# Dilated attention: projection and attention in one block, the row of maxima on ScalarE's queue, later keys zeroed on GpSimd

### What is the reference?

```python
SEGMENTS = ((128, 1), (256, 2), (512, 4))
qx, kx, vx = jnp.split(x @ c_attn_w + c_attn_b, 3, axis=-1)
q = (qx @ q_w + q_b) ... * D ** -0.5 ; k = (kx @ k_w + k_b) ... ; v = (vx @ v_w + v_b) ...
# in each branch, on the gathered positions:
scores = jnp.where(causal, q @ k.T, finfo.min)
m = scores.max(-1); p = jnp.exp(scores - m); s = p.sum(-1)
o = p @ v / s ; lse = m + log(s)
# the branches are merged by exp(lse - max lse), then
x = layernorm(x + y @ o_w + o_b)
```

### What was edited?

The projection's block is merged into the attention's: q and k parts of batches 0 to 2 and the values of batch 0 are projected ahead of the maxima of batch 0, those of batch 3 and the values of batch 1 among them. Values are made one batch further ahead. The parts lie in the space of x, which is therefore loaded later. ScalarE issues the transfer of the row of maxima. The mask product ahead of the scores is gone: GpSimd sets the later keys of each exponent tile to zero before the weighted product, which now comes four steps later, with six exponent tiles. The maxima of the next batch are spread over 20 steps, not 22.

```diff
-PROBS = 5
-WEIGH_LATER = 3
+PROBS = 6
+WEIGH_LATER = 4
-MAX_STEPS = 22
+MAX_STEPS = 20
-FIRST_BRANCHES_AT, KEEP_FIRST_AT, LAST_BRANCH_AT = MAX_STEPS, MAX_STEPS + 1, MAX_STEPS + 2
-VALUES_AT = {18: 0, 20: 1}
+FIRST_BRANCHES_AT, KEEP_FIRST_AT, LAST_BRANCH_AT, SEND_ROW_AT = MAX_STEPS, MAX_STEPS + 1, MAX_STEPS + 2, MAX_STEPS + 4
+MAXIMA_EACH = 4
+VALUES_AT = {19: 0, 21: 1}
...
+        parts = k["x"][:, :, :].bitcast(F16)
+        hi, lo = parts[:, 0:2 * QK_TILES, :], parts[:, 2 * QK_TILES:4 * QK_TILES, :]
+        product = score + u_bank[0:1]
...
         @block.sync
+            store(0)
+            wait_stored(0)
+            stacks.load(sp, 0)
+            store(1)
+            wait_stored(1)
+            stacks.load(sp, 1)
+            sp.wait_ge(ones_set, TILES)
+            sp.wait_ge(v_kept.sem, v_kept.at(0, TILES))
+            values.store(sp, 0)
+            store(2)
+            values.load(sp, 0)
+            store(3)
+            wait_stored(2)
+            wait_stored(3)
+            sp.wait_ge(v_kept.sem, v_kept.at(1, TILES))
+            values.store(sp, 1)
+            sp.wait_ge(m_best.sem, m_best.at(0, 2))
+            sp.dma_start(k["x"][:, :, :], w["x"]).then_inc(x_loaded, 16)
+            values.load(sp, 1)
             stacks.load(sp, 2)
-            sp.dma_start(k["x"][:, :, :], w["x"]).then_inc(x_loaded, 16)
-            for i in range(B):
-                sp.wait_ge(m_best.sem, m_best.at(i, 2))
-                sp.dma_start(stacks.q[i % 3][MAX_ROW:ROWS, :, :], mt[:, :]).then_inc(m_row[i % 2].sem, 16)
...
         @block.gpsimd
+            def past_only(s):
+                part = probs[:, s % PROBS, :, :]
+                pool.wait_ge(exp_done.sem, s + 1)
+                pool.affine_select(out=part, in_=part, compare_op=ALU.is_ge, fill=0.0, base=0, pattern=[[0, 4], [1, P]],
+                                   channel_multiplier=-1).then_inc(exp_kept.sem, 1)
...
         scores(s), TensorE
+                if s == 0:
+                    pe.wait_ge(lo_ready.sem, lo_ready.at(B - 1, QK_TILES))
-                pe.matmul(bank[:, :], k["ident16"][:, :], k["causal_t"][:, :], start=True, stop=False, skip_group_check=True)
                 for m in range(4):
                     last = pe.matmul(bank[:, m * P:(m + 1) * P], stacks.kk[i % 3][0:ROWS, h, c], stacks.q[i % 3][0:ROWS, h, c],
-                                     start=False, stop=True, skip_group_check=True)
+                                     start=True, stop=True, skip_group_check=True)
         weighted(s), TensorE
-                pe.wait_ge(exp_done.sem, s + 1)
+                pe.wait_ge(exp_kept.sem, s + 1)
...
+            for i in range(B - 1):
+                for j in range(QK_TILES):
+                    project_in(i, j)
+                if i < 2:
+                    value(0, i)
             for half in range(3):
                 stacks.wait_edges(pe, half)
-            stacks.wait_loaded(pe, 0)
             pe.wait_ge(mx_set, 1)
             for u in range(UNITS):
+                if u % MAXIMA_EACH == 0:
+                    turn = u // MAXIMA_EACH
+                    if turn < QK_TILES:
+                        project_in(B - 1, turn)
+                    elif turn < QK_TILES + 2:
+                        value(1, turn - QK_TILES)
+                if u == 0:
+                    stacks.wait_loaded(pe, 0)
                 maximum(0, u)
...
         @block.scalar
+            def send_row(i):
+                act.wait_ge(m_best.sem, m_best.at(i, 2))
+                act.dma_start(stacks.q[i % 3][MAX_ROW:ROWS, :, :], mt[:, :]).then_inc(m_row[i % 2].sem, 16)
+            for i in range(B):
+                if i >= 2:
+                    act.wait_ge(stored[i % 2].sem, stored[i % 2].at(i // 2, 0))
+                for j in range(QK_TILES):
+                    act.wait_ge(product_done.sem, product_done.at(i, j + 1))
+                    act.activation(hi[:, i % 2 * QK_TILES + j, :], product[j][:, :], ACT.Identity,
+                                   bias=bias[:, j:j + 1]).then_inc(hi_ready.sem, 1)
             keep_first(0)
+            send_row(0)
...
+                if i < B and u == SEND_ROW_AT:
+                    send_row(i)
         @block.vector
             for u in range(UNITS):
+                if u % MAXIMA_EACH == 0:
+                    turn = u // MAXIMA_EACH
+                    if turn < QK_TILES:
+                        low(B - 1, turn)
+                    elif turn < QK_TILES + 2:
+                        keep_values(1, turn - QK_TILES)
                 maximum(0, u)
```

More of the change, by code:

```diff
@@ L523 @@
 ADD_AT = {quad_step(3, 7): 0, quad_step(3, 9): 1}
+BIAS_AT, SETTLE_AT = quad_step(1, 0), quad_step(3, 10)
 APPLY_AT = quad_step(3, 12)
@@ L526 @@
 KEEP_X_AT = {quad_step(3, 14): 0, quad_step(3, 16): 1}
-FIRST_BRANCHES_AT, KEEP_FIRST_AT, LAST_BRANCH_AT = MAX_STEPS, MAX_STEPS + 1, MAX_STEPS + 2
-VALUES_AT = {18: 0, 20: 1}
-KEEP_VALUES_AT = {19: 0, 21: 1}
+FIRST_BRANCHES_AT, KEEP_FIRST_AT, LAST_BRANCH_AT, SEND_ROW_AT = MAX_STEPS, MAX_STEPS + 1, MAX_STEPS + 2, MAX_STEPS + 4
+QK_TILES = 2 * KD
+MAXIMA_EACH = 4
+VALUES_AT = {19: 0, 21: 1}
+KEEP_VALUES_AT = {20: 0, 22: 1}
 LAST_STEP = (B - 1) * UNITS + max(KEEP_X_AT)
@@ L543, in max_units, with dilated_attention @@
     return [(i, n) for n in range(UNITS * u // MAX_STEPS, UNITS * (u + 1) // MAX_STEPS)]
-def dilated_attention(nc, k, w, stacks, values, wv, bv, wo, bo):
+def dilated_attention(nc, k, w, q_dram, k_dram, stacks, values):
     with Stage(nc) as ctx:
@@ L556, in ps @@
             return ctx.enter_context(nc.psum_tensor(f"a_{name}", [P, SEQ], F32))
+        wq, wk, wv, wo, bias, bv, bo = (k[n] for n in ("wq0", "wk0", "wv0", "wo0", "qk_bias0", "v_bias0", "o_bias0"))
+        parts = k["x"][:, :, :].bitcast(F16)
+        hi, lo = parts[:, 0:2 * QK_TILES, :], parts[:, 2 * QK_TILES:4 * QK_TILES, :]
         mx = sb("mx", [P, MAX_SLOTS, H], F16)
-        mrow = sb("mrow", [H, 2, SEQ])
+        mrow = sb("mrow", [H, SEQ])
         mt = sb("mt", [H, SEQ], F16)
@@ L579, in dilated_attention @@
         biased = sig("biased", 1)
+        exp_kept = sig("exp_kept", UNITS)
         x_loaded, ctx_loaded = ctx.semaphore("a_x_loaded"), ctx.semaphore("a_ctx_loaded")
@@ L582, in dilated_attention @@
         v_done, v_kept = sig("v_done", 2), sig("v_kept", TILES)
+        product_done, hi_ready, lo_ready = (sig(n, QK_TILES) for n in ("product_done", "hi_ready", "lo_ready"))
+        stored = [sig(f"stored{n}", 16 * 2 * QK_TILES) for n in range(2)]
+        ones_set = ctx.semaphore("a_ones_set")
+        product = score + u_bank[0:1]
         block = ctx.enter_context(nc.Block())
@@ L586, in _, with store @@
         def _(sp):
-            stacks.load(sp, 2)
-            sp.dma_start(k["x"][:, :, :], w["x"]).then_inc(x_loaded, 16)
-            for i in range(B):
-                sp.wait_ge(m_best.sem, m_best.at(i, 2))
-                sp.dma_start(stacks.q[i % 3][MAX_ROW:ROWS, :, :], mt[:, :]).then_inc(m_row[i % 2].sem, 16)
-                if i == 1:
-                    sp.wait_ge(t_done.sem, t_done.at(0, UNITS))
+            def store(i):
+                for j in range(QK_TILES):
+                    dst, n = (q_dram if j < KD else k_dram), i % 2 * QK_TILES + j
+                    rows = slice((j % KD) * P, (j % KD + 1) * P)
+                    sp.wait_ge(hi_ready.sem, hi_ready.at(i, j + 1))
+                    sp.dma_start(dst[0, rows, batch_cols(i)], hi[:, n, :]).then_inc(stored[i % 2].sem, 16)
+                    sp.wait_ge(lo_ready.sem, lo_ready.at(i, j + 1))
+                    sp.dma_start(dst[1, rows, batch_cols(i)], lo[:, n, :]).then_inc(stored[i % 2].sem, 16)
@@ new lines, in wait_stored @@
+            def wait_stored(i):
+                sp.wait_ge(stored[i % 2].sem, stored[i % 2].at(i // 2 + 1, 0))
+            for half in (0, 1, 2):
+                stacks.set_edges(sp, k["edges"], half)
+            store(0)
[7 more added lines that the diff above has]
+            values.store(sp, 0)
@@ new lines, in _ @@
+            store(2)
[8 more added lines that the diff above has]
+            values.load(sp, 1)
+            stacks.load(sp, 2)
+            for b in range(1, B):
+                sp.wait_ge(m_best.sem, m_best.at(b, 2))
+                if b + 1 < B:
+                    sp.wait_ge(v_kept.sem, v_kept.at(b + 1, TILES))
+                    values.store(sp, b + 1)
+                sp.wait_ge(t_done.sem, t_done.at(b - 1, UNITS))
+                if b == 1:
@@ L594, in _ @@
                     stacks.load(sp, 3)
-                if i == 2:
-                    sp.wait_ge(t_done.sem, t_done.at(1, UNITS))
+                if b == 2:
                     sp.dma_start(k["ctxT"][:, :, :], w["ctxT"]).then_inc(ctx_loaded, 16)
[L598 to L603, removed]
+                if b + 1 < B:
+                    sp.wait_ge(exp_read.sem, exp_read.at(b - 1, UNITS))
+                    values.load(sp, b + 1)
@@ L607, in _, with bias, project_in @@
         def _(pool):
```

(72 more changed lines are left out.)

### Where does the old version spend its time?

One profiled execution on the slowest core, in us unless ns is written; L12 is line 12 of the kernel. 1 busy time (PEld: TensorE's weight loads), 2 busy tenths in 40 slices (PEclk: granted clock), 3 DMA queues, 4 the chain that ended last, 5 costly groups with the idle time before them and its releaser, 6 DMA issues. The chain is left out here.

```text
span 1808.6 us, 28472 instructions
## 1 busy us (share of the span) xinstructions
PE 1447.9 (80%) x9526; PEld 840.1 (46%) x9527; DVE 876.9 (48%) x2030; ACT 568.8 (31%) x1128; POOL 270.6 (15%) x236
## 2 busy tenths in 40 slices
PE   7188988769994059999983657998989969999997
PEld 4055655435553048787752442333424224444544
DVE  3064533224335634454459557675757143636353
ACT  2013333411113323333331311354545622212221
POOL 0020000000006723333127310000000010000000
PEclk9669888979995579999986766798989989999999
DMA  6953331020405734444233056204140040000000
GB/s 149 197 94 81 33 112 65 1 94 12 157 1 185 259 110 137 140 143 139 65 123 115 25 59 108 85 8 53 15 45 1 1 189 1 12 0 12 0 12 12
DMA packets 78545, 137.82 MB, mean 76 GB/s; under 512 B 9219, under 2 KB 57340, under 8 KB 77180
## 3 DMA queue, kind: packets, MB, share of 16 engines
q1 hardware_dynamic: 69628, 123.04, 26.9%
q0 software_dynamic: 3072, 8.39, 1.4%
q10 hardware_dynamic: 5760, 5.25, 0.8%
HBM read 94.06 MB, written 42.21 MB: 75 GB/s over the span
## 5 line engine op out<-in xcount | busy, mean ns | idle before, releaser
L2386 DVE CUSTOM_DVE_ANT_0 c_masked<-c_bank,c_masks 128x512 f32<-128x512 f32 x256 | 165.7, 690 | 75.2 <-PE c_bank L2262 74.4
L2362 ACT ACTIVATE c_probs<-c_score 128x512 f32<-128x512 f32 x256 | 145.5, 602 | 110.1 <-PE c_score L2291 103.2
L1575 PE MATMUL e_h<-e_xh,m_wh 128*128 128x128 f16 x640 | 128.8, 225 | 0.1
L1575 PE MATMUL e_h<-e_xl,m_wh 128*128 128x128 f16 x640 | 126.3, 221 | 0.0
L1575 PE MATMUL e_h<-e_xh,m_wl 128*128 128x128 f16 x640 | 126.1, 221 | 0.0
L813 DVE TENSOR_REDUCE a_mx<-a_max 128x4 f16<-128x512 f32 (+2 forms) x192 | 81.1, 465 | 91.2 <-PE a_max L629 90.7
L2262 PE MATMUL c_bank<-c_ks,c_qs 65*128 65x512 f16 x256 | 112.8, 446 | 7.5 <-PEq L47 5.6
L1627 ACT ACTIVATE e_hf<-e_h,e_b_in 128x128 f32<-128x128 f32 x320 | 91.5, 369 | 74.5 <-PE e_h L1575 74.3
L2579 DVE CAST f_high<-f_hf 128x512 bf16<-128x512 f32 x96 | 44.4, 463 | 144.7 <-ACT f_hf L2560 143.7
L789 ACT ACTIVATE a_probs<-a_score 128x512 f32<-128x512 f32 x112 | 66.9, 597 | 141.8 <-PE a_score L660 141.8
L2290 PE MATMUL c_score<-c_masks,ident 128*128 128x512 f16 x256 | 100.6, 393 | 12.0 <-DMA c_ks<-k_parts 11.4
(11 more groups left out here) (368 smaller groups left out, 2948.3 us busy)
## 6 DMA issues: line engine op xcount, KB each, us to landing
g_raw<-in_moe_w SPq DMA_DIRECT2D x32, 512.0 KB, 4.4
e_raw<-in_ffn_w SPq DMA_DIRECT2D x32, 352.0 KB, 3.4
ffn_high<-e_raw_high SPq DMA_DIRECT2D x32, 176.0 KB, 1.9
ffn_low<-e_raw_low SPq DMA_DIRECT2D x32, 176.0 KB, 2.0
f_wl<-ffn_low SPq DMA_DIRECT2D x1, 5632.0 KB, 23.1
x_slots<-x_zeros SPq DMA_DIRECT2D x1, 5120.0 KB, 16.4
e_xt<-x_slots SPq DMA_DIRECT2D x40, 128.0 KB, 2.0
y_slots<-e_y ACTq DMA_DIRECT2D x40, 128.0 KB
```

What stands on the lines that cost most here:

```text
L1575: last = pe.matmul(hb[half * GROUPS + g][:, n * P:(n + 1) * P], weights(ws, base + (c * HID + hc * P), P), xs[:, half, c * P:(c + 1) * P], ...
L2362: act.activation(probs[:, n % 2, h, :], score[p % SCORE_BANKS][:, :], ACT.Exp).then_inc(exp_done.sem, 1)
L2386: dve.tensor_tensor_reduce(masked[:, u % 2, :], banks[u % MAX_BANKS][:, :], mask_q[:, t, :], 1.0, MASKED, ALU.add, ALU.max, mx[:, t, h:h + ...
```

### How long did it take before?

| what | value |
| --- | --- |
| median of 3 runs | 1810.17 us (1810.07 to 1810.32) |
| profiled execution: own time, span | 1810.44 us, 1808.6 us |
| mean granted clock | 0.864 |
| TensorE busy | 1447.9 us (80%) |
| VectorE busy | 876.9 us (48%) |
| ScalarE busy | 568.8 us (31%) |
| GpSimd busy | 270.6 us (15%) |
| DMA | 137.82 MB, mean 76 GB/s |

### Faster or slower?

New time over old: 0.971, so faster.

| kernel | median | runs | ratio to the kernel before, 95% interval |
| --- | --- | --- | --- |
| before, beside these runs | 1810.24 us | 1810.07 to 1812.24 (4) | |
| changed | 1759.3 us | 1752.74 to 1761.26 (4) | 0.971 (0.9683 to 0.9736) |

The change makes the kernel 51 us faster. The prediction was 1738 us with a range of 1718 to 1768 us: the time lies inside it, with about 70% of the forecast gain of 72 us. The profiled execution took 1761.26 us, its span 1759.5 us, its mean granted clock 0.866 (before 0.864).

What follows compares the result with a forecast made beforehand. The prediction took TensorE to bound the attention block. Its terms, 25 + 16 + 14 + 20 = 75 us, less a little for new waits, gave 1738 us, range 1718 to 1768 us.

Steps and rivals of the forecast that it cites:

- Step 1: Attention scores: removing the 512-column mask product, 112 members of 0.22 us each, takes 25 us off TensorE's path.
- Step 2: After waits for the row of maxima: three stretches of about 10 us near half clock, at full clock, give back 14 us.
- 3 us that the forecast had taken off: Whole kernel: a little taken off the summed gain of 75 us for new waits.
- Step 3: Start of each later batch: of TensorE's 19 us of waits for the row of maxima, 16 us go.
- Step 4: Ahead of attention: maxima start at 52 to 58 us, about 34 us earlier; net gain 20 us.
- Step 5: Attention steps: GpSimd's 112 selections over 128x512, 0.63 us each against steps of about 1.5 us, stay off the path.
- The slower side that was named: GpSimd's fp32 selection takes 2.5 us, GpSimd becomes the rate (280 us, not 229), kernel about 1841 us; chance of slower 0.04.

### Why was the prediction right on the whole and wrong on the clock?

**The main cause.** The 51 us come from the rest of the change, the merged block and the earlier row of maxima above all, and not from the product taken away. With the mask product put back into the changed kernel, and all else kept, it took 1759.6 us against 1759.3 us: what the 112 products cost, the clock that they kept up paid for. Taking them away alone in the kernel before, with the zeroing on GpSimd, made it no faster but slightly slower, 1819.7 us against 1811.1 us (ratio 1.0033, interval 1.0006 to 1.0061). The row sent earlier on ScalarE's queue was worth 17 us alone (1792.2 us against 1808.8 us), and in the changed kernel the first exponent comes 22.5 us earlier.

**Step 1, the product gives 25 us (112 x 0.22 us): the product itself was sized rightly, its effect on the end was not.** The forecast took the mask product ahead of each unit's scores as a plain cost. At full clock the steps of batch 3 come every 0.90 us with it and every 0.68 us without it. But after the clock fell at 282 us the steps without it came every 1.13 us, more than the 0.90 us with it. First the kernel before, then the changed one, from their timelines:

```profile
322.65 0.38 PE L656 MATMUL a_score<-causal_t,ident 128*128 128x512 f16 x1
...
323.55 0.39 PE L656 MATMUL a_score<-causal_t,ident 128*128 128x512 f16 x1
```

```profile
261.21 0.40 PE L636 MATMUL a_score<-a_qs,a_ks 66*128 66x128 f16 x4
...
261.90 0.40 PE L636 MATMUL a_score<-a_qs,a_ks 66*128 66x128 f16 x4
262.23 0.42 PE L649 MATMUL a_u<-a_probs,a_ve 128*32 128x128 f32 x8
262.58 0.40 PE L636 MATMUL a_score<-a_qs,a_ks 66*128 66x128 f16 x4
...
281.44 0.66 PE L689 MATMUL a_misc<-ident,x 128*128 128x128 f32 x4 [2.35 <-ACT x L376]
...
287.98 0.61 PE L636 MATMUL a_score<-a_qs,a_ks 66*128 66x128 f16 x4
288.52 0.66 PE L649 MATMUL a_u<-a_probs,a_ve 128*32 128x128 f32 x8
289.11 0.61 PE L636 MATMUL a_score<-a_qs,a_ks 66*128 66x128 f16 x4
```

From 261.90 to 262.58 us a step takes 0.68 us, from 287.98 to 289.11 us it takes 1.13 us, with the same work.

**Step 2, three stretches at low clock go and give back 14 us: this is the step that failed, with its sign.** The forecast took the time at 1.2 GHz as a fixed tail of about 10 us behind each wait for the row, and let it go with the wait. Its length depends on what TensorE does behind the wait. Time at the low level between the first scores and the next stage rose from 61 to 87 us instead of falling by 28 us. After the same wait of 2.94 us the kernel with the product was at full clock within 4 us, and the one without was still at 0.50 after 43 us. In batch 0 this held in every trace: the four kernels with the product there were back at full clock after 4 to 5 us, the three without it after 45 to 48 us. With the product put back in batch 0 alone, the changed kernel fell to 1749.1 us (1746.8 to 1753.6), 10 us faster with 28 products more. A rough estimate puts the step's error at half of the 26 us too many and half of the 28 us that did not go, 13 + 14 = 27 us. The forecast missed by 21 us. The difference is about what lay on the other side: 3 us that the forecast had taken off, 2.5 us more from the front and 2.2 us behind the attention, less a halt of TensorE of 2.4 us that no term had. So the time is inside the range because the range left room for an error of this size, not because the clock was foreseen.

The mask product is not all that decides. Late in batch 3, after the same wait of 2.35 us and with the same steps without the product, the clock was low for 16 us in the changed kernel, for 7 us in the one with the product in batch 0 only, and for about 3 us in the one that held the load of x back. Why these differ stays open.

The Trainium skill, "TensorE: Matmul & The Clock Gate", section "What's actually happening", says that the throttled state is the default and that activity releases it. The traces agree in direction: in batch 0 more work in a step released it in 4 to 5 us. They also show that the busy time of the profile can't be used as that activity: the low clock stood through 28.00 busy us of 28, and through 43.00 of 43.

**Step 3, 16 us of waits for the row: right.** The forecast's 19 us of waits held the 2.9 us of batch 0, which did not go; at the starts of batches 1 to 3 it was 6.73 + 5.20 + 4.48 = 16.4 us, and they became 0.46 and 0.42 us and none that the trace shows for batch 3. Two of them in the kernel before:

```profile
242.80 0.61 PE L656 MATMUL a_score<-causal_t,ident 128*128 128x512 f16 x1 [5.20 <-DMA a_qs<-a_mt]
...
306.94 0.61 PE L656 MATMUL a_score<-causal_t,ident 128*128 128x512 f16 x1 [4.48 <-DMA a_qs<-a_mt]
```

It needed more than ScalarE's queue. With that queue and the maxima spread over 20 steps alone, the kernel before took 1792.2 us (ratio 0.9897), and 6.5 us of waits stayed, 2.6 us of them for the values themselves and the others while the values' loads filled the DMA engines. In the merged block the values are made a batch ahead; that this is what removed the rest fits the traces, but was not run by itself.

**Step 4, the front, 20 us net: right, with one part missed.** The maxima began at 51.8 us (forecast 52 to 58), and the first exponent 22.5 us earlier. The missed part is the row of batch 0, which is issued in the same instant as the 2 MB load of x and took 7.5 us to land, where it had taken 2.1 us; the first scores waited 8.5 us. When the load of x was held until that row had landed, the wait was 3.1 us and the first scores came 5 us earlier, and the clock stayed low for 46 us of batch 0 all the same. The Trainium skill, "DMA: Bandwidth & Descriptors", section "Issuing engines are not separate DMA queues", says that transfers of all issuing engines run on the same 16 DMA engines and interleave; the traces agree: ScalarE issued the row both times, and it landed in 7.5 us beside SyncE's load of x and in 2.2 us ahead of it.

**Step 5, GpSimd stays off the path: right.** The zeroing took 637 ns per fp32 tile against 625 ns of the fp16 constant, and TensorE waited 0.4 us in sum for it. The margin is smaller than the forecast said, which set it against steps of 1.5 us: the shortest steps take 0.68 us, just above the 0.64 us of the zeroing. The slower side that was named, four times that duration, was the wrong danger. What went the other way was the clock.

**What stays open.** How the 34 us beside the row's 17 us divide between the 22.5 us of the front and the rest was read from traces, not isolated, since the merge was not run alone. What in the steps without the product let the clock of batch 0 return at last isn't settled. In all three kernels it came while TensorE ran 2.6 to 3.3 us of value products (128x256, fp32), which the steps before did not hold: at 149 us in the changed kernel, at 142 us with the load of x held back, at 170 us in the kernel before without its mask product. No run moved these products alone. Nor did a run tell what in the mask product counts, its length, its full 128x128 weights or the closing of small gaps.

### What carries over to other kernels?

Price work that you take off TensorE at both clock levels, and ask whether what is left will bring the clock back after the next wait; a product that looks like pure overhead can pay for itself in clock. Where the steps become lighter, remove the waits first: waits and halts of 1.7 to 3.1 us were followed by a fall of the clock here, and behind a batch's first wait the drop lasted longer with the light steps in each pair compared. Such a drop varies in length from kernel to kernel, so read more than one trace before you price it. A small transfer put on another engine's queue still shares the DMA engines with a large load that leaves in the same instant; hold that load until the small transfer has landed.

### What was not expected of the hardware?

TensorE stood shown as wholly busy at 1.2 GHz for 43 us (125 to 168 us) with the product gone, where with it the clock was back in 4 us.

In four of the kernels TensorE halted for 2 to 3 us inside a run of products with no semaphore to wait for, always while the DMA engines were full (share 1.09 to 1.14). The changed kernel, the one with the product in all batches, the one with it in batch 0, and the one that held the load of x back:

```profile
178.46 0.92 PE L679 MATMUL a_misc<-wo,a_yT 128*128 128x256 f32 x3 [2.42 <-issue]
```

```profile
121.16 0.41 PE L650 MATMUL a_u<-a_probs,a_ve 128*32 128x128 f32 x4 [2.60 <-issue]
```

```profile
120.84 0.41 PE L652 MATMUL a_u<-a_probs,a_ve 128*32 128x128 f32 x4 [3.11 <-issue]
```

```profile
172.39 0.92 PE L680 MATMUL a_misc<-wo,a_yT 128*128 128x256 f32 x3 [2.12 <-issue]
```

Here the bracket names "issue", so the profile shows no releaser. The clock fell after each. The cause was not tested.
